# Value sums with the values as weights in four column groups, softmax sums by TensorE, and folds between top-k rounds

**Profiler page.** How to read it: one execution, slowest core, us unless ns; L and a number is a source line. 1 busy time by engine, 2 the same in 40 slices (tenths; PEclk the granted TensorE clock), 3 DMA queues, 4 the chain that set the end, 5 groups by cost and what they waited for, 6 DMA issues and landing times. The chain is left out here.

```text
span 654.0 us, 13799 instructions
## 1 busy us (share of the span) xinstructions
PE 541.5 (83%) x4770; PEld 482.6 (74%) x4770; DVE 357.9 (55%) x1215; ACT 299.2 (46%) x745; POOL 346.7 (53%) x424
## 2 busy tenths in 40 slices
PE   4779899999999999985000699999999999989980
PEld 3578788888888888863000599999999999989870
DVE  2645449999999999999997022222222222222220
ACT  0156476777777777762002244444444444433430
POOL 3355555666665556641120756666556666655431
PEclk9869789999999999996555699999999999999995
DMA  8991000200020002002902188988989899878722
GB/s 234 359 363 60 10 17 18 91 17 18 18 82 18 18 19 81 18 18 87 324 1 49 55 238 240 253 239 245 254 231 251 239 255 241 241 216 232 206 24 24
DMA packets 79720, 91.55 MB, mean 140 GB/s; under 512 B 8453, under 2 KB 53158, under 8 KB 79654
## 3 DMA queue, kind: packets, MB, share of 16 engines
q1 hardware_dynamic: 67455, 76.88, 36.6%
q0 software_dynamic: 10752, 12.64, 11.6%
q10 hardware_dynamic: 1447, 1.18, 0.8%
HBM read 75.21 MB, written 15.47 MB: 139 GB/s over the span
## 5 line engine op out<-in xcount | busy, mean ns | idle before, releaser
L994 ACT ACTIVATE probT<-score_ps,b1T 128x128 f32<-128x128 f32 x384 | 109.8, 368 | 170.2 <-PE score_ps L1224 170.2
L1224 PE MATMUL score_ps<-xT,w 128*128 128x128 f32 x1024 | 133.2, 284 | 0.5 <-DVE xT L865 0.5
L1224 PEld LDWEIGHTS score_ps<-xT,w 128*128 128x128 f32 x1024 | 127.4, 199 | 1.5 <-DVE xT L865 0.9
L484 POOL DMA_INDIRECT out_dram<-x,meta x48 | 77.6, 1617 | 88.5 <-DVE x L882 64.6
L882 DVE TENSOR_SCALAR x<-bank,meta 128x256 f32<-128x256 f32 x48 | 23.2, 484 | 156.0 <-DMA out_dram<-x,meta 132.2
L419 POOL TENSOR_TENSOR prob<-top,prob 128x1232 f32<-128x1232 f32 x32 | 72.0, 2249 | 22.5 <-DVE top L638 22.5
L1118 PE MATMUL score_ps<-proj,probT 124*128 124x34 f32 (+2 forms) x640 | 77.7, 271 | 0.1
L1118 PEld LDWEIGHTS score_ps<-proj,probT 124*128 124x128 f32 (+1 forms) x640 | 77.2, 194 | 0.3 <-ACT probT L926 0.3
L466 POOL DMA_INDIRECT meta<-table,slot_of x48 | 47.3, 985 | 32.4 <-DMA table<-prob 18.1
L392 POOL TENSOR_SCALAR ln_var<-ln_mv 128x1 f32<-128x1 f32 (+1 forms) x40 | 9.3, 234 | 100.4 <-DVE ln_mv L669 69.6
L596 DVE MAX8 m<-work 112x8 f32<-112x256 f32 x128 | 53.6, 419 | 3.4
(11 more groups left out here) (180 smaller groups left out, 901.6 us busy)
## 6 DMA issues: line engine op xcount, KB each, us to landing
w<-in_L_ffn_W_dram SPq DMA_DIRECT2D x160, 256.0 KB, 3.8
xall<-in_L_ffn_W_dram SPq DMA_DIRECT2D x60, 256.0 KB, 3.9
proj<-in_L_ffn_W_dram SPq DMA_DIRECT2D x20, 256.0 KB, 3.8
xall<-in_x_dram SPq DMA_DIRECT2D x8, 512.0 KB, 10.3
normed<-x SPq DMA_DIRECT2D x32, 128.0 KB, 1.7
out_dram<-xall SPq DMA_DIRECT2D x8, 512.0 KB, 3.7
table<-prob ACTq DMA_DIRECT2D x2, 384.0 KB, 4.8
meta<-table,slot_of POOLq DMA_INDIRECT x48, 3.7
```

The costliest lines, as they stand in the source:

```text
L484: pool.indirect_dma_start(out_rows, bass.IndirectOffsetOnAxis(ap=meta[:, e, 0:1].bitcast(U32), axis=0), yo[:, e % 2, :], None, compute_op= ...
L994: act.activation(hT[:, e % 2, m, :], h_psum[e % 2][:, m, :], ACT.Gelu, bias=b1T[:].rearrange("p n c -> p (n c)")[:, NM * e + m:NM * e + m + 1]
L1224: mm = pe.matmul(h_psum[e % 2][:, m, :], w1[e % W][:, sl, k, c::2], xgT[:, e % 2, k, :], start=(k == 0), stop=(k == KC - 1))
```

**Old kernel.**

| | before |
|---|---|
| median of 3 runs | 652.71 us (649.82 to 653.41) |
| the profiled execution's own time | 655.85 us |
| its span | 654.0 us |
| PE / DVE / ACT / POOL busy, whole span | 541.5 / 357.9 / 299.2 / 346.7 us |
| 120 to 255 us (loop with top-k): PE / DVE / ACT / POOL | 131.3 / 128.0 / 97.8 / 82.9 of 135 us, granted clock 1.00 |
| 255 to 330 us (end of the loop, tail) | 44.7 / 72.6 / 30.9 / 28.2 of 75 us, clock 0.79 |
| 330 to 380 us (merge, first gathers and experts) | 14.5 / 27.3 / 8.6 / 20.3 of 50 us, clock 0.59 |
| 400 to 640 us (experts) | 232.4 / 58.9 / 97.0 / 139.6 of 240 us, clock 0.99 |

**Reference program.**

```python
x = x + tanh(g_xattn) * xattn(layernorm(x), ctx, mask, Wq, Wk, Wv, Wo)  # 4 x 1024 tokens, 256 wide; 16 heads of 16, 77 keys, causal
x = x + tanh(g_ffn) * ffn(layernorm(x), Wr, W1, b1, W2, b2)

def ffn(x):                                         # 48 experts, 4 slices, 128 tokens an expert
    xf = x.reshape(-1, 256)
    vals, idx = top_k((xf @ Wr.T).T, 128)           # each expert picks its tokens
    w = softmax(vals, axis=-1)
    h = gelu(einsum('ecd,esdm->ecsm', xf[idx], W1) + b1)
    y = (einsum('ecsm,esmk->ecsk', h, W2) + b2).reshape(48, 128, 256) * w
    return zeros.at[idx].add(y)
```

**Patch.** The value sums take V as weights, 32 columns (two heads) at a time in one of four column groups of the array, with the turned probabilities as the moving data; the result lies already turned, and the sums are no longer turned by TensorE. The softmax denominators come from TensorE too, with a block of kept-key marks (`dblk`) as weights. VectorE takes the reciprocal of the 128x256 denominators, ScalarE copies the value sums out of PSUM behind the exponential, and GpSimd multiplies them. The logits of a tile are computed one step later, and the second norm's rows are turned at the end of the step. The lists are folded one after the other, four operations in each step of the loop from step 18 on, three in each of the three last steps and the rest between the last rounds. Token numbers are stored to a table of their own during the loop; the first six experts gather their token numbers from it. The merge leaves a reduction to TensorE, followed by 18 matmuls whose result is not used.

```diff
     n = min(CH, FLAT - a)
-    return a, n, a // NK, (a + n - 1) // NK - a // NK + 1
+    g0, g1 = a // (HR * NK), (a + n - 1) // (HR * NK)
...
+
+SLOTS = slot(NCH)
+PAIRS = sorted((j, g, i) for g in range(RG) for j, i in enumerate(
+    i for i in range(NCH) if chunk(i)[2] <= HR * g < chunk(i)[2] + chunk(i)[3]))
...
-        ot_ps, y_psum = bank[3][:, 0:D], bank[3][:, D:2 * D]
-        pv_psum, lg_psum = score_ps[:, 0:KC, PV_AT:PV_AT + HH * DV], score_ps[:, KC, LG_AT:]
+        den_psum, y_psum = bank[3][:, 0:D].rearrange("p (c t) -> p c t", c=KC), bank[3][:, D:2 * D]
+        num_psum, lg_psum = score_ps[:, 0:KC, PV_AT:PV_AT + P], score_ps[:, KC, LG_AT:]
+        kept_ps = bank[1][0:CH, 2 * E * S:2 * E * S + SLOTS * B].rearrange("p (w b) -> p w b", b=B)
         score_out = score_ps[:, :, 0:WIDE].rearrange("p g (c x) -> p g c x", c=KC)
...
+            def store_ids(g):
+
+                sp.wait_ge(s["filed"], 2 * LT * (g + 1) + 4)
+                rows = idtab.rearrange("(e b u h c) w -> b h u e (c w)", e=E, b=B, u=2, h=GB)[g // GB][g % GB]
+                for half in range(2):
+                    sp.dma_start(rows[half], ids[G2 * half:G2 * half + E, g, :]).then_inc(s["ids_stored"], 16)
...
-                pool.tensor_copy(lidx_by_step[:, q:q + 1, :], i8[:, v:v + 1].rearrange("p a r w -> p a (r w)")
-                                 ).then_inc(s["filed"], 1)
+                pool.tensor_scalar(ids_by_step[:, q:q + 1, :], i8[:, v:v + 1].rearrange("p a r w -> p a (r w)"),
+                                   listbase[:, q // LT:q // LT + 1], None, ALU.add).then_inc(s["filed"], 1)
...
+            def weigh_sums(t):
+
+                v = t % 2
+                pool.wait_ge(s["inv_done"], t + 1)
+                pool.wait_ge(s["num_sb"], t + 1)
+                if t >= 2:
+                    pool.wait_ge(s["y_ps"], t - 1)
+                pool.tensor_tensor(oT[:, v, :, :], o_sb[:, v, :].rearrange("p (c t) -> p c t", c=KC),
+                                   inverse[:, v, :, :], ALU.mult).then_inc(s["o_ready"], 1)
...
+            def table_ids(a, b):
+
+                pool.wait_ge(s["filed"], 2 * LT * b + 4)
+                pool.tensor_copy(tab[:, a:b, :, 0].bitcast(U32), ids[:, a:b, :]).then_inc(s["tab_ids"], 1)
+
+            pool.wait_ge(s["pt_ps"], len(GROUPS) * NT)
+            table_ids(0, NG - 1)
...
             pool.wait_ge(s["slots_ready"], 1)
-            pool.wait_ge(s["table_stored"], 32)
+            pool.wait_ge(s["ids_stored"], 16 * 2 * NG)
             for u in range(2):
                 pool.wait_ge(x2_stored[u], 16 * NT // 2)
+            for e in range(3):
+                gather_ids(e)
+            for e in range(4):
+                gather_tokens(e)
+                if e + 3 < FIRST:
+                    gather_ids(e + 3)
+            pool.wait_ge(s["table_stored"], 32)
+            gather_meta(0)
+            gather_tokens(4)
+            gather_meta(1)
             pool.wait_ge(s["out_stored"], 16 * 2 * B)
-            for e in range(LEAD):
-                gather_meta(e)
...
-                    link(dve.tensor_copy(vblk[0:rows].rearrange("p b (c i) w -> p c b i w", c=KC)
-                                         [:, :, :, i, 0:nh * DV], block_ps(i)), True)
+                    link(dve.tensor_copy(vblk[0:rows].rearrange("p b c w -> p c b w")
+                                         [:, :, :, slot(i) * DK:(slot(i) + nh) * DK], block_ps(i)), True)
...
+                link(dve.tensor_copy(dblk.rearrange("p b (w d) -> p b w d", d=DK),
+                                     kept_ps.rearrange("p w (b a) -> p b w a", a=1)
+                                     .broadcast_to([CH, B, SLOTS, DK])))
...
+            def invert(t):
 
                 v = t % 2
-                pv = pv_psum.rearrange("p c (h d) -> p c h d", d=DV)
-                inverse = den[:, v, :].rearrange("p (c h a) -> p c h a", c=KC, a=1)
-                dve.wait_ge(s["pv_ps"], KC * t + KC)
-                dve.reciprocal(inverse, pv[:, :, :, DK:DV]).then_inc(s["den_done"], 1)
-                dve.wait_ge(s["den_done"], t + 1)
+                dve.wait_ge(s["sum_ps"], t + 1)
                 if t >= 2:
-                    dve.wait_ge(s["oT_ps"], t - 1)
-                dve.tensor_tensor(o_sb[:, v, :].rearrange("p (c h d) -> p c h d", c=KC, d=DK), pv[:, :, :, 0:DK],
-                                  inverse.broadcast_to([P, KC, HH, DK]), ALU.mult).then_inc(s["o_ready"], 1)
+                    dve.wait_ge(s["o_ready"], t - 1)
+                dve.reciprocal(inverse[:, v, :, :], den_psum).then_inc(s["inv_done"], 1)
...
+            def fold(n=1):
+
+
+                for i in range(folded[0], min(folded[0] + n, FOLD * (NG - 2))):
+                    l, stage, part = 1 + i // FOLD, (i % FOLD + 1) // 2, (i % FOLD + 1) % 2
+                    a, b = folds[(stage + 1) % 2], folds[stage % 2]
+                    if stage == 0:
+                        dve.wait_ge(s["filed"], 2 * LT * (l + 1) + 4)
+                    if i and (stage == 0 or part == 0):
+                        dve.wait_ge(s["premerge"], i)
+                    if stage == 0:
+                        ins = dve.tensor_tensor(b, a if l > 1 else lval[:, 0, :], lval[:, l, ::-1], ALU.max)
+                    else:
+                        ins = compare(dve, a, b, 1, CAP >> stage, part)
+                    ins.then_inc(s["premerge"], 1)
+                    folded[0] += 1
+
             def step(k):
                 q, at = k - PICK, (k - PICK) % LT
-                picking = k >= PICK
+                picking, folding = k >= PICK, k > PICK + 2 * LT
                 if there(k, SLAG):
                     tops(k - SLAG)
+                if there(k, OLAG):
+                    first_sum(k - OLAG)
                 if picking:
                     if at == 0:
                         load_logits(q // LT)
                     most_of(q, at, 0)
-                    take_out(q, at, 0)
-                    most_of(q, at, 1)
-                    places_of(q, at, -1)
-                    take_out(q, at, 1)
-                    places_of(q, at, 0)
-                    most_of(q, at, 2)
-                if there(k, DLAG):
-                    weighted(k - DLAG)
-                if picking:
-                    places_of(q, at, 1)
-                    take_out(q, at, 2)
-                if there(k, OLAG):
-                    first_sum(k - OLAG)
-                if picking:
-                    most_of(q, at, 3)
                 if there(k, OLAG):
                     second_stats(k - OLAG)
                 if picking:
-                    places_of(q, at, 2)
+                    take_out(q, at, 0)
+                    places_of(q, at, 0)
+                    most_of(q, at, 1)
                 if there(k, OLAG):
                     second_aggr(k - OLAG)
+                if there(k, DLAG):
+                    invert(k - DLAG)
+                if picking:
+                    take_out(q, at, 1)
+                    places_of(q, at, 1)
+                    most_of(q, at, 2)
+                    take_out(q, at, 2)
+                    places_of(q, at, 2)
+                    most_of(q, at, 3)
+                if folding:
+                    fold(2)
                 if picking:
                     take_out(q, at, 3)
+                    places_of(q, at, 3)
+                if folding:
+                    fold(2)
 
...
@@ -772,11 +828,12 @@
                 for rr in range(RS):
                     q = STEPS - LT + at
                     most_of(q, at, rr)
-                    places_of(q, at, rr - 1)
+                    fold()
                     take_out(q, at, rr)
-                    order_some()
-                    order_some()
-            assert next(ordering, None) is None
+                    places_of(q, at, rr)
+                    if at > 1:
+                        fold()
+            assert folded[0] == FOLD * (NG - 2)
...
             for g in range(NG):
-                then(dve.tensor_scalar(above[:, g, :], slot_f, cuts[:, 0, g:g + 1], cuts[:, 1, g:g + 1], ALU.is_ge,
-                                       ALU.mult), g + 1 < NG)
-            then(dve.tensor_reduce(place, above.rearrange("p l c -> p c l"), AX.X, ALU.add))
-            then(dve.tensor_tensor(place, place, base_f, ALU.add))
-            assert merged[0] == MERGE_PLACE, merged[0]
+                then(dve.tensor_scalar(steps16[:, g, :], slot_f, cuts[:, 0, g:g + 1], cuts[:, 1, g:g + 1], ALU.is_ge,
+                                       ALU.mult), True)
             dve.wait_ge(s["turn"], 1)
             dve.tensor_copy(slot_of[:], bank[0][:, 0:E]).then_inc(s["slots_ready"], 1)
...
-                if there(k, GLAG):
-                    turn_out(k - GLAG, (u + GLAG) % 2, "x2T_ps", xt_ps, x2T, "x2T_sb")
...
                 if there(k, SLAG):
                     t, v = k - SLAG, (u + SLAG) % 2
                     act.wait_ge(s["p_sub"], t + 1)
```

(224 more changed lines are left out.)

148 lines of the change are left out of this document (48 added, 100 removed).

**Estimate beforehand.** VectorE was taken to be full and set the pace in later loop steps, while early ones had TensorE waiting on other engines. Terms +9 - 5 - 4 - 3.7 - 4 gave -8 us: 646 us, range 634 to 660.

**After the run.** The kernel now needs 5.7% more time.

The changed kernel takes 690.44 us (median of 4 runs, 686.52 to 695.08) where the kernel before takes 653.06 us: the ratio is 1.0573, with an interval of 1.0526 to 1.062. It is slower by 37 us. Its profiled execution took 691.24 us, with a span of 689.4 us, 35.4 us more than before.

A forecast was written before the change was run, and what follows sets the result against it.

The forecast's parts named there:

- A multiply leaves and the reciprocal widens, about even: VectorE in the loop: the multiply that leaves and the wider reciprocal about cancel, so no net time was counted.
- a collision with GpSimd as the way to slower: Loop folds collide with GpSimd; with the value copy about 0.8 us a tile over 25 tiles, ending at 665; slower 0.23.
- Folds in the loop, +9 us: Two pairs of folds enter each of 16 steps, at most 15 us; slack takes a third or more, leaving +9 us.
- The tail, -5 us: Tail of top-k rounds: 26 folds instead of 46, 10 pairs less, -5 us.
- The early steps, -4 us: Early loop steps: turned rows and logits are taken later, so TensorE is held up less, an estimated -4 us.
- Merge -3.7 and gathers -4 us: Merge: sort saves 1.8 us, dropped reduction 1.87; gathers not waiting for the table and a warmed first half expert: -4 together.
- TensorE as before: Loop, values: 48 instructions a tile take 2.4 us, as much as before; little gain beyond the sums' turns that fall away.
- this copy as a way to slower: Value copy behind the exponential lengthens the loop step; with fold collisions about 0.8 us a tile over 25 tiles; slower 0.23.

**Why the prediction was wrong.**

The forecast was 8 us faster (646 us); the kernel became 37 us slower. The main cause is one VectorE instruction. The change turns the value sums, so that the denominators lie 256 to a partition instead of 16, and the reciprocal grows from 128x16 to 128x256: from 0.239 to 1.733 us, 6.2 ns for each further element. The loop was already paced by VectorE, busy for 179.1 of its 189.1 us. With that instruction replaced by a multiplication of the same shape (0.411 us), the changed kernel took 660.8 us instead of 690.4; and the kernel before, with nothing but its reciprocal widened, took 697.6 us, its step longer by 1.52 us where the instruction is longer by 1.505.

The Trainium skill's page "VectorE: DVE Perf Modes", in "First, the fixed hardware budget", says that the reciprocal is an iterative divide with a repeat count. The traces agree that it is dear, 6.2 ns for an element against 1.6 in the multiplication that took its place (411 ns for 256); the count itself no trace shows.

Point by point:

- "A multiply leaves and the reciprocal widens, about even": this step failed. No row priced a wide reciprocal, and the forecast let its growth cost no more than the multiply that leaves, 0.42 us; it cost 1.49. A pair of 0.24 and 0.42 us became 1.73 us, about 1.07 us more in each of 24 steps with top-k and the two last ones, 28 us.
- A second cause was not in the forecast at all. VectorE's order was changed so that the copy of a group's logits stands behind a gated sum. By then GpSimd has begun its subtraction of 2.25 us, and the copy ends only when that has: 2.17 us instead of 0.28 in six of seven cases, 1.70 in the first. With the copy put back ahead of the sum, the changed kernel took 678.2 us, 14 less. The change also computes the logits one step later, and where they end behind the row maxima the copy is held at its old place too: the first of the seven still took 2.37 us there. The forecast named a collision with GpSimd as the way to slower, but looked for it at the folds, which take 0.218 us in the mean.
- The Trainium skill's "SBUF — State Buffer", "Who interferes with whom", says that VectorE in a two-port mode, which copies can enter, and GpSimd share a pair of ports, and that whoever issues first has them for its whole instruction while the other waits. The traces agree: 0.28 us if the copy begins 0.16 us ahead of the subtraction, 2.17 us if 0.22 us behind it, 2.37 us if 0.03 us behind it.
- Folds in the loop, +9 us: in the changed kernel a step that copies no logits takes 8.56 us in the mean before they begin and 9.01 with them, one that does 10.94 and 11.67; over 16 steps that is 8.4 us. The size was right.
- The tail, -5 us: it became 1.5 us longer, because two of the wide reciprocals and one of the held copies stand in it. With the inversion left out and the copy put back it is 3.6 us shorter.
- The early steps, -4 us: +0.4 as changed, -6.5 us with the inversion alone left out. The looser order is a gain that the reciprocal ate.
- Merge -3.7 and gathers -4 us: measured -5.9 and -1.8, the same sum. The sort's 14 operations took 2.74 instead of 5.08 us once GpSimd no longer worked beside them.
- TensorE as before: 32 instructions with 32 columns each took 1.07 us and the 16 of the denominators 1.07, so 2.1 us against 2.4. This was right.

With the inversion left out alone the kernel gets back 32 us, with the copy put back alone 14, with both 36, and it is then level with the one before (ratio 1.0028, 0.9989 to 1.0066). One reason why both give less than the sum is that the second cause is only partly undone: three of the seven copies are still held for 2.37 us, as their logits end 0.07 us behind the row maxima.

Even so the loop with both edits takes 202.2 us, 13.1 more than before, a step 8.42 us against 7.88. About 5 us of it are the three held copies. About 5 more are a longer ring: ScalarE's copy of the value sums stands between TensorE's values and the next scores, and no step takes less than 8.08 us. A step of the same run without top-k, in which VectorE is busy for 2.95 us, takes 8.11 as well. The forecast named this copy as a way to slower, as one behind the exponential; in the step read here TensorE's values end after the exponential, by 0.08 us. The remaining 3 us or so are folds: without any fold in the loop it took 203.8 us, but with six copies held instead of three. What the loop loses takes back most of what early steps, tail, merge and gathers gain, 18 us. That the ring is what holds the other steps is argued from the timelines; no run shortened it.

**What to carry to other kernels.**

Price an instruction by its operation and not only by its shape: here a reciprocal paid for each element about four times what a multiply paid (6.2 against 1.6 ns), so it belongs where the data is narrowest, before a broadcast and not behind it. When an engine is full, a change of its order is a change of cost: see which instruction of the neighbour runs at the new place, and whether the data are there when the place comes. Putting the instruction back is then not always enough. And when a copy moves between one engine's last stage and the next step, draw every chain that ends at it.

**What the runs showed that was not expected.**

- The reciprocal on VectorE takes 1.73 to 1.74 us for 128x256 and 0.239 for 128x16, from PSUM in both kernels.
- The same copy of 112x256 takes 0.28 or 2.17 us, by a difference of 0.4 us in when it starts relative to GpSimd; with 0.2 us, 0.03 us behind instead of 0.16 ahead, it takes 2.37.
- Four column groups share the array on fp32 as the scores' row groups do: 32 instructions of 128 columns took 1.07 us, 33 ns each, where the 16 of the scores, of 154 columns, took 0.81, 51 ns each.
- The logits computed one step later come as late as the row maxima: 4.2 to 4.6 us ahead of them before, 0.07 us behind them in the steps whose copy stayed held.
